# Reads of shared tables moved to PSUM and low one-hots moved to ScalarE in a three-pass graph kernel

### What does this kernel compute?

```python
# layer 0: 3125 nodes, 103125 edges sorted by dst, C = 256, H = 8 heads of 32
score = jnp.einsum('ehd,ehd->eh', q[edge_dst], k[edge_src])
score = jnp.clip(score / math.sqrt(HD), -10.0, 10.0)
ex = jnp.exp(score - smax[edge_dst])          # segment_max over dst
alpha = ex / den[edge_dst]                    # den = segment_sum(ex, edge_dst)
wv = segment_sum(alpha[:, :, None] * v[edge_src], edge_dst)
# then projection, layer norm, MLP, residuals, layer norm -> feature
# layer 1, on the same edges
z = proj_s[src] + proj_t[dst]
z = jnp.where(z >= 0, z, 0.2 * z)
e = (z @ W_attn.T)[:, 0]
denom = jax.ops.segment_sum(jnp.exp(e - m[src]), src)
msg = feature[src] * alpha[:, None]           # alpha = e_exp / denom[src]
agg = jax.ops.segment_sum(msg, dst)
out = agg @ W_fc.T + b_fc                     # then residual and layer norm
```

### What does the change do?

In pass one the exponentials (2 x 8 for each pair) are copied by VectorE from SBUF to PSUM one pair earlier than the product that reads them; the clip becomes a scalar_tensor_tensor with a table of the lower bound; and the query products go through three PSUM banks where five were used. In pass two the low one-hots of the source come from ScalarE (30 distances and 5 one-hot steps a visit) and lie tile by tile; the two narrow columns are added straight from PSUM; the attention vector is read from PSUM from the third visit on; and the product of high one-hots and exponentials is made in three steps at pairs 5, 7 and 9 where it was one step at pair 7. Semaphores that are declared or merged, and a list of them that gets shorter, are left out of the diff.

```diff
@@ -121,12 +121,13 @@
         attn_lo = sb("attn_lo", [P, C])
         attn_hi = sb("attn_hi", [P, C])
         eps = sb("eps", [P, 1])
+        floor = sb("floor", [P, 2 * H])
 
 
         ndst_f = sb("ndst_f", [P, TPAD])
         src_f = sb("src_f", [P, TPAD])
         src_hib = sb("src_hib", [P, TPAD], BF16)
-        src_lob = sb("src_lob", [P, TPAD], BF16)
+        src_lon = sb("src_lon", [P, TPAD])
         e_all = sb("e_all", [P, TPAD])
 
 
@@ -195,9 +196,9 @@
         hn = sb("hn", [P, NB, C])
         tr = sb("tr", [P, NB, KC, P])
         xt = tr
-        stats0 = sb("stats0", [P, NB, 6])
-        mv0 = sb("mv0", [P, NB, 2])
-        rstd0 = sb("rstd0", [P, 2, NB])
+        stats0 = prod[:, 2, 0:6 * NB].rearrange("p (s n) -> p s n", s=NB)
+        mv0 = prod[:, 2, 6 * NB:8 * NB].rearrange("p (s n) -> p s n", s=NB)
+        rstd0 = prod[:, 2, 8 * NB:10 * NB].rearrange("p (a s) -> p a s", a=2)
         normed = hn[:, 0]
         hn_flat = hn[:].rearrange("p s c -> p (s c)")
         src_rows = xwm_flat[:, NB * C:NB * C + TPAD].bitcast(I32).rearrange("p (b e) -> p b e", b=TB)
@@ -257,6 +258,8 @@
         px = psum("px", [P, 6, 512])
         pa = psum("pa", [P, 512])
         pn = psum("pn", [P, 512])
+        ex_bank = px[:, RING, 0:2 * FLIGHT * H].rearrange("p (j h) -> p j h", h=H)
+        attn_bank = pa[:, C:2 * C]
 
         def streamed(p):
             return p // RING % 2 == 0
@@ -514,8 +519,8 @@
         by_block = spare[:, block_at + 5 * BLOCKS + 1:block_at + 5 * BLOCKS + 3]
 
         den_at = kv_at + G * P // 2 + 16
-        lo_hot = spare_b[:, 2 * den_at:2 * den_at + G * P].rearrange("p (n j) -> p n j", j=G)
-        low_iota = spare_b[:, 0:G * P].rearrange("p (n j) -> p n j", j=G)
+        lo_hot = spare_b[:, 2 * den_at:2 * den_at + G * P].rearrange("p (j n) -> p j n", j=G)
+        lo_away = spare_b[:, 0:G * P].rearrange("p (j n) -> p j n", j=G)
         hi_at = 2 * den_at + G * P
         hi_hot = spare_b[:, hi_at:hi_at + G * W].rearrange("p (n j) -> p n j", j=G)
         iota_j = spare_b[:, hi_at + G * W:hi_at + 2 * G * W].rearrange("p (n j) -> p n j", j=G)
@@ -935,11 +940,11 @@
                     pe.wait_ge(hot_t[L], v * HALVES + p // RING + 2)
 
                 if L == 0:
-                    pe.wait_ge(mul1, v * PAIRS + p + 1)
+                    pe.wait_ge(mul1, v * PAIRS + p + 1 + FLIGHT - RING)
                 else:
                     pe.wait_ge(slots_free[1], v * PAIRS + p + 1 + PAIRS - RING)
                 for i in (0, 1):
-                    into = px[:, p % FLIGHT, i * C:i * C + width] if L == 0 else px[:, 2 * (p % RING) + i, 0:width]
+                    into = px[:, p % RING, i * C:i * C + width] if L == 0 else px[:, 2 * (p % RING) + i, 0:width]
                     for a in range(3):
                         mm = pe.matmul(into, hots_t[L][:, 2 * p + i, :], flat(visit_parts[:, bass.ds(parity, 1), a, 0:width]),
                                        start=(a == 0), stop=(a == 2))
@@ -1082,8 +1087,9 @@
             def denominators(v, g):
                 if g == 0:
                     pe.wait_ge(dv, v + 1)
+                pe.wait_ge(lo_hots, v * HALVES + g + 1 + HALVES)
                 for j in range(g * R, (g + 1) * R):
-                    mm = pe.matmul(pn[:, 0:3 * W], lo_hot[:, :, j], hi_ex[:, :, :, j].rearrange("p a n -> p (a n)"),
+                    mm = pe.matmul(pn[:, 0:3 * W], lo_hot[:, j, :], hi_ex[:, :, :, j].rearrange("p a n -> p (a n)"),
                                    start=False, stop=True, skip_group_check=True)
                 mm.then_inc(dpe, 1)
 
@@ -1351,23 +1357,53 @@
                     act.copy(target[:, s, 0:C], px[:, s, C:2 * C]).then_inc(na, 1)
 
 
-            def node_half(v):
+            def low_onehots(t0, v, h):
+
+                act.wait_ge(lo_hots, v * HALVES + h + 1)
+                act.sem_inc(act_seen, 1)
+                for j in range(h * R, (h + 1) * R):
+                    ins = act.activation(lo_away[:, j, :], iota_b[:], ACT.Abs, bias=src_lon[:, bass.ds(t0 + j, 1)])
+                ins.then_inc(lo_far, 1)
+                act.wait_ge(lo_far, v * HALVES + h + 1)
+                act.sem_inc(act_seen, 1)
+                act.wait_ge(dpe, v * HALVES + h + 1)
+                act.activation(lo_hot[:, half(h), :], lo_away[:, half(h), :], ACT.Relu, bias=1.0, scale=-1.0).then_inc(lo_hots, 1)
+
+            fetch_low, value_low = visit_registers(act, "act_low", "tile")
+
+            def node_half(v, earlier=None):
+                if earlier is not None:
+                    fetch_low(earlier)
+                    t0, = value_low()
                 for h in range(HALVES):
+                    if earlier is not None:
+                        low_onehots(t0, earlier, h)
                     node_distances(1, v, h)
                     if h:
                         node_onehots(1, v, h - 1)
                 node_onehots(1, v, HALVES - 1)
 
+            def low_half(v):
+                fetch_low(v)
+                t0, = value_low()
+                for h in range(HALVES):
+                    low_onehots(t0, v, h)
+
             def score_exps(v):
                 act.wait_ge(zs, v * len(ZS) + ZS["masked"])
                 act.wait_ge(shift_set, 3)
                 act.activation(ex_v, dots[:, 2], ACT.Exp, bias=shift[:, 0:1]).then_inc(den_ex, 1)
 
+            act.sem_inc(lo_hots, HALVES)
             node_half(0)
-            with act.Fori(0, total - 1) as u:
-                node_half(act.snap(u + 1))
-                score_exps(u)
+            node_half(1)
+            score_exps(0)
+            with act.Fori(0, total - 2) as u:
+                node_half(act.snap(u + 2), u)
+                score_exps(act.snap(u + 1))
+            low_half(visit_before(act))
             score_exps(last_visit(act))
+            low_half(last_visit(act))
 
             act.wait_ge(ev, 5)
             act.activation(e_all[:], e_all[:], ACT.Exp, bias=shift[:, 0:1]).then_inc(ea, 1)
@@ -1385,6 +1421,7 @@
             dve.memset(zeros[:], 0.0).then_inc(tables, 1)
             dve.memset(ones, 1.0)
             dve.memset(ones_row[:], 1.0)
+            dve.memset(floor[:], -CLIP)
             for i, n in enumerate((1, 2, W - EARLIEST, W - SETTLED)):
                 dve.memset(before_end[:, i:i + 1], float(n))
             dve.memset(parts[:, 0:NB, :, C:CW], 0.0)
@@ -1415,7 +1452,7 @@
             dve.wait_ge(tables, 12)
             dve.tensor_copy(src_hi[:], dst_i[:]).then_inc(tables, 1)
             dve.wait_ge(tables, 13)
-            dve.scalar_tensor_tensor(out=src_lob[:], in0=src_hi[:], scalar=float(-P), in1=src_f[:], op0=ALU.mult, op1=ALU.add).then_inc(tables, 1)
+            dve.scalar_tensor_tensor(out=src_lon[:], in0=src_hi[:], scalar=float(P), in1=src_f[:], op0=ALU.mult, op1=ALU.subtract).then_inc(tables, 1)
             dve.tensor_scalar(attn_lo[:], attn[:], SLOPE, None, ALU.mult).then_inc(tables, 1)
             dve.tensor_scalar(attn_hi[:], attn[:], 1.0 - SLOPE, None, ALU.mult).then_inc(tables, 1)
             dve.memset(e_all[:], 0.0).then_inc(tables, 1)
@@ -1549,7 +1586,7 @@
 
                 dve.wait_ge(expd[0], v * PAIRS + p + 1 + PAIRS)
                 landed(dve, 0, total, v, p)
-                dve.tensor_tensor(prod[:, p % 3].rearrange("p (j c) -> p j c", j=2), px[:, p % FLIGHT, :].rearrange("p (j c) -> p j c", j=2),
+                dve.tensor_tensor(prod[:, p % 3].rearrange("p (j c) -> p j c", j=2), px[:, p % RING, :].rearrange("p (j c) -> p j c", j=2),
                                   kv_pairs[p][:, :, 0:C], ALU.mult).then_inc(mul1, 1)
 
             def scores(v, p):
@@ -1559,14 +1596,20 @@
 
             def clipped(v, p):
                 dve.wait_ge(red1, v * PAIRS + p + 1)
-                dve.tensor_scalar(score[:, p % FLIGHT], score[:, p % FLIGHT], CLIP, -CLIP, ALU.min, ALU.max).then_inc(clp1, 1)
+                dve.scalar_tensor_tensor(out=score[:, p % FLIGHT], in0=score[:, p % FLIGHT], scalar=CLIP,
+                                         in1=floor[:].rearrange("p (j h) -> p j h", j=2), op0=ALU.min, op1=ALU.max).then_inc(clp1, 1)
+
+            def spread(v, p):
+
+                dve.wait_ge(exp1, v * PAIRS + p + 1)
+                dve.tensor_copy(ex_bank[:, pair(p)], sums_in[:, pair(p), C:C + H]).then_inc(spread_ex, 1)
 
             def messages(v, p):
 
-                dve.wait_ge(exp1, v * PAIRS + p + 1)
+                dve.wait_ge(spread_ex, v * PAIRS + p + 1)
                 dve.tensor_tensor(sums_in[:, pair(p), 0:C].rearrange("p j (h d) -> p j h d", h=H),
                                   kv_pairs[p][:, :, C:2 * C].rearrange("p j (h d) -> p j h d", h=H),
-                                  sums_in[:, pair(p), C:C + H].unsqueeze(3).broadcast_to([P, 2, H, HD]),
+                                  ex_bank[:, pair(p)].unsqueeze(3).broadcast_to([P, 2, H, HD]),
                                   ALU.mult).then_inc(slots_free[0], 1)
 
             def sums_kept(v):
@@ -1608,6 +1651,8 @@
```

(47 more changed lines are left out.)

### What does the profiler show before the change?

One profiled execution on the slowest core, in us unless ns is written; L12 is line 12 of the kernel. 1 busy time (PEld: TensorE's weight loads), 2 busy tenths in 40 slices (PEclk: granted clock), 3 DMA queues, 4 the chain that ended last, 5 costly groups with the idle time before them and its releaser, 6 DMA issues.

```text
span 3153.2 us, 54517 instructions
## 1 busy us (share of the span) xinstructions
PE 2182.0 (69%) x11461; PEld 1560.9 (50%) x11462; DVE 2215.7 (70%) x6391; ACT 1175.9 (37%) x2751; POOL 2052.3 (65%) x1970
## 2 busy tenths in 40 slices
PE   3767777767777776999555555555555554898988
PEld 1345555545555554878333333333333333777776
DVE  4568777777777777233566666666666666999998
ACT  0066666666666664444322222222222210111111
POOL 0077777777777777400577777777777773666665
PEclk9889999999999998999665556665556556999999
DMA  4577777777777777111688888888888887878876
GB/s 131 185 235 235 232 232 233 232 225 232 233 230 234 229 231 212 52 60 57 186 242 246 243 244 246 247 245 247 247 247 242 245 244 235 267 260 273 266 263 220
DMA packets 365787, 698.83 MB, mean 222 GB/s; under 512 B 77381, under 2 KB 247103, under 8 KB 365738
## 3 DMA queue, kind: packets, MB, share of 16 engines
q0 software_dynamic: 134784, 425.63, 45.8%
q1 hardware_dynamic: 220010, 255.75, 25.8%
q10 hardware_dynamic: 10944, 16.89, 1.5%
HBM read 597.23 MB, written 100.85 MB: 221 GB/s over the span
## 4 chain that ended last, share of the span: by engine, by line
POOL 38%; DMA 18%; issue 18%; PE 15%; DVE 8%; SPq 1%; POOLq 1%; ACT 1%; DVEq 1%; ACTq 0%
POOL sb_ring L823 16%; POOL sb_w L823 9%; POOL sb_parts L823 7%; POOL sb_slots L823 5%; DMA sb_slots<-kv_rows,sb_idx 4%; PE ps_px L1037 3%; PE ps_px L1048 3%; DMA sb_ring<-kv_rows,sb_idx 3%; DMA sb_ring<-proj_rows,sb_idx 2%; PE ps_px L1127 2%; DMA sb_w<-narrow_rows,sb_idx 2%; DMA sb_msg<-lo_rows 2%; PE ps_pa L1127 2%; DMA sb_xwm<-feat_rows,sb_idx 2%; PE ps_px L920 2%
## 5 line engine op out<-in xcount | busy, mean ns | idle before, releaser
L944 PE MATMUL ps_px<-sb_parts 128*128 x2430 | 530.1, 382 | 370.6 <-DVE sb_wide L1745 369.5
L944 PEld LDWEIGHTS ps_px<-sb_parts 128*128 128x128 bf16 x2430 | 286.3, 129 | 581.5 <-DVE sb_wide L1745 464.6
L823 POOL DMA_INDIRECT sb_ring<-proj_rows,sb_idx x324 | 318.0, 982 | 326.5 <-issue 324.6
L823 POOL DMA_INDIRECT sb_ring<-kv_rows,sb_idx x324 | 327.4, 1010 | 223.1 <-issue 217.9
L823 POOL DMA_INDIRECT sb_w<-narrow_rows,sb_idx x324 | 364.3, 1124 | 98.8 <-issue 92.0
L823 POOL DMA_INDIRECT sb_parts<-kv_rows,sb_idx x324 | 334.0, 1031 | 98.7 <-issue 91.7
L944 PE MATMUL ps_px<-sb_parts,sb_xwm 128*128 x2430 | 343.1, 278 | 21.2 <-DMA sb_parts<-part_rows 16.1
L957 PE MATMUL ps_pa<-sb_wide,sb_onehot 128*128 128x264 f32 x864 | 254.7, 418 | 148.9 <-DVE sb_wide L1567 132.7
L957 PE MATMUL ps_px<-sb_wide,sb_onehot 128*128 128x264 f32 x756 | 218.7, 414 | 143.9 <-DVE sb_wide L1567 141.0
L1752 DVE SCALAR_TENSOR_TENSOR sb_prod<-sb_wide,sb_attn_hi 128x256 f32<-128x256 f32 x810 | 309.9, 419 | 0.0
L1212 ACT ACTIVATE sb_parts<-sb_bits,sb_nn_tab 128x768 bf16<-128x768 int16 x135 | 126.0, 935 | 478.6 <-DMA sb_bits<-dst_short 391.4
(11 more groups left out here) (281 smaller groups left out, 4450.0 us busy)
## 6 DMA issues: line engine op xcount, KB each, us to landing
sb_bits<-dst_short SPq DMA_DIRECT2D x280, 192.0 KB, 4.8
x_edges<-sb_ring SPq DMA_DIRECT2D x54, 768.0 KB, 4.5
sb_slots<-x_edges SPq DMA_DIRECT2D x54, 768.0 KB
x_edges<-sb_slots SPq DMA_DIRECT2D x27, 768.0 KB, 5.1
sb_w<-x_edges SPq DMA_DIRECT2D x27, 768.0 KB
sb_msg<-lo_rows SPq DMA_DIRECT2D x28, 576.0 KB
kv_rows<-sb_slots ACTq DMA_DIRECT2D x25, 256.0 KB, 2.7
sb_parts<-part_rows SPq DMA_DIRECT2D x28, 193.5 KB, 4.5
```

The lines of the kernel that those rows point to most:

```text
L823: pool.indirect_dma_start(out=out[:, i, :], out_offset=None, in_=rows, in_offset=bass.IndirectOffsetOnAxis(ap=idx[:, 2 * p + i:2 * p + i + ...
L944: mm = pe.matmul(into, hots_t[L][:, 2 * p + i, :], flat(visit_parts[:, bass.ds(parity, 1), a, 0:width]), start=(a == 0), stop=(a == 2))
```

### How long did it take before?

| what | value |
|---|---|
| time, median of 3 runs | 3140.42 us |
| time of the profiled execution | 3155.14 us, span 3153.2 us |
| busy PE, DVE, POOL, ACT | 2182.0, 2215.7, 2052.3, 1175.9 us |
| chain that ended last, by engine | POOL 38%, DMA 18%, issue 18%, PE 15%, DVE 8% |
| 200 to 1200 us (inside pass one) | POOL busy 769.9 us, DVE busy 771.8 us, DMA share 0.78 |
| POOL gathers into sb_slots, pass one and pass two (162 each) | mean 990 and 985 ns |
| DVE low one-hots, L1729 (25 inside 1400 to 2560 us) | mean 2153 ns |
| DVE high one-hots times exponentials, L1733 (24) | mean 1331 ns |
| DVE message product, L1567, pass one | mean 680 to 682 ns |
| DVE dot with the attention vector, L1752 (810) | mean 419 ns |
| ACT distances of 128 columns, L1224 (810) | mean 389 ns |
| ACT distances and one-hots of 768 columns, around 2002 us | 0.94 and 0.83 us |

### What was predicted before the run?

GpSimd's issue of gathers was taken to bound passes one and two. Of the stretch 108 us go, 10 us are added after the last visit, net about 98 us, a few lost to DMA queues: 3048 us, range 3010 to 3095 us.

### What happened to the run time?

The kernel now needs 3.5% less time.

The changed kernel takes 3031.89 us in the median of eight runs (3026.01 to 3034.12), against 3140.82 us before (3133.71 to 3152.16, eight runs). The ratio is 0.9646, with a 95% interval of 0.9629 to 0.9663: faster by 109 us by the medians and 111 us by the ratio. The forecast was 3048 us in a range of 3010 to 3095 us. The two profiled executions differ by more, 121 us (spans of 3153.2 and 3032.1 us), since that of the kernel before (3155.14 us) is some 14 us above its median.

A forecast was written before the change was run, and what follows sets the result against it.

The forecast's parts named there:

- Passes bound by the issue: Passes one and two: GpSimd issues a gather in 0.95 us after a 0.30 us gap, 30 taking 37.5 us a visit.
- 108 us of stretch taken away, 46 in pass one and 62 in pass two: Gathers lengthened beyond 0.95 us by VectorE instructions: about 50 and 72 us in the passes, of which 108 us go.
- 14 us of stretch: Left in: 4 us in pass one for finishing steps, 10 us in pass two for high one-hots and their three products.
- 10 us added after the last visit: Before the denominators, ScalarE's low one-hots stand alone where VectorE took 2.2 us; 10 us put down.
- A few us lost in denser DMA queues: DMA queues, already busy 0.78, get denser as the gathers speed up; a few us lost.
- TensorE's wait at pair 10 of each visit, absorbed by the 15 pairs of slots: Pass two: the later third product holds TensorE, and VectorE for perhaps 2.5 us a visit; the 15 slots absorb it.
- ScalarE's 16 us a visit, in slack: Pass two: 30 x 0.39 + 5 x 0.83 us added, beside about 9 us of a 39 us visit, at no cost.
- The way to the other side: VectorE and TensorE lag in pass two, copy and DMA queues hold pass one: 3165 us; slower given 0.03.

### Why was the prediction right, and where its terms were off?

**The main cause.** Passes one and two are set by GpSimd's issue of gathers, 0.95 us after a gap of 0.30 us each. Before the change a gather that started while VectorE ran an instruction with two SBUF inputs and no PSUM input stood still until that instruction was near its end; the change took one input to PSUM or the instruction to ScalarE, and the gathers lost their tails. Shown by one operand: four more 1.22 us products a visit in pass two left the time at 3031.11 us with one input in PSUM and took it to 3065.98 us with both in SBUF. And by undoing: with the exponentials read from SBUF again in pass one the kernel took 3082.87 us, with the low one-hots back on VectorE 3057.34 us, with the attention vector in SBUF 3048.19 us, and with the high one-hots' product in one step 3038.06 us, where the changed kernel takes 3031.89 us. The four steps up in the ratio to the kernel before, 0.0167, 0.0092, 0.0049 and 0.0032, add to 0.0340 of the 0.0354 that the whole change brought. What is left, about 4 us, is within the intervals. The traces leave more: by the lengths of the passes the four bring back 100 of 118 us (42.6 of 52.6 in pass one), though the traced execution before was 14 us above its median. The narrow columns and the new order of the steps were not undone alone.

**Passes bound by the issue: right.** The gaps before the gathers stayed at 98.8 us for 324 of them, while the mean gather went from 1124 to 956 ns for the narrow rows and from 1031 to 952 ns for pass one's largest group. Pass one now lasts 1014.7 us from first to last start and pass two 1022.3 us, against 810 x 1.25 = 1012.5 us.

**108 us of stretch taken away, 46 in pass one and 62 in pass two: about right.** The traces show 52.6 and 65.0 us, 10 us more in all. The prediction left 14 us of stretch in; 12 us remain over the floor of the two passes.

**10 us added after the last visit: too large.** The way from pass two's last gather to pass three's first went from 42.0 to 45.0 us. ScalarE's one-hots do stand on the chain there, from 2505 to 2519 us, but before the change the loads and one-hots that pass three needs filled most of the same stretch.

**A few us lost in denser DMA queues: not seen.** From 1700 to 2400 us the DMA share rose from 0.84 to 0.87 and the rate from 245 to 261 GB/s, and the gathers still started every 1.26 us. These two terms would be 13 of the 16 us between the forecast of 3048 us and 3031.89 us. But the traces have more stretch taken away, too, and differ by 12 us more than the medians do, so this division is an estimate.

**TensorE's wait at pair 10 of each visit, absorbed by the 15 pairs of slots: right.** The third product of high one-hots made TensorE and then VectorE wait (VectorE's 2.41 us in the visit looked at), and over pass two VectorE's waits for TensorE before its sums with the gathered rows rose from 10 to 102 us. The kernel with one product has 25 us of them and is 6 to 10 us slower all the same.

**ScalarE's 16 us a visit, in slack: right, and a little less.** The 30 distances of 386 ns overlap, so with the one-hot steps they keep it busy for 13.5 us a visit. It is busy for 403 us of 700 in pass two, and no gather waits for it.

**The way to the other side (3165 us, the issues shorter but VectorE and TensorE not following): not taken.** The passes ended 2 and 10 us above the pace of the gathers, and adding 76 us of VectorE work between 1700 and 2400 us left the kernel's time where it was.

How long a gather is held follows one line: the product's end, less the gather's start, less 0.13 us. In the kernel before, 264 gathers between 500 and 1000 us and between 1700 and 2400 us are longer than 0.98 us; all of them started under such an instruction and follow the line within 0.05 us. In the changed kernel 30 in the same windows are as long, and all of them follow it. It gives 1.86 us for the low one-hots of 2.15 us (2.82 us measured for 0.95), 0.50 us for a message product (1.46), and 1.05 us for an extra product (2.00). The Trainium skill, page "SBUF — State Buffer", section "SBUF: two separate sides", says that VectorE and GpSimd share a pair of ports as an exclusive lock for a whole instruction, taken by VectorE in a 2-port mode or with two SBUF inputs; these traces agree: the gather waits for the rest of the product, and does not where one input is in PSUM. The page also says that whichever starts first holds the pair for its whole instruction, and that two SBUF inputs stand only against a GpSimd operation that reads SBUF. Here a gather did not hold the products: in the kernel before, a message product that started 0.03 us after a gather, at 708.27 us, ran its 0.69 us, and the gather its 0.95 us. Where the two start within 0.01 us of each other, as at 610.90, 866.38 and 977.28 us, the product takes 0.73 us where 0.68 is usual, and the gather keeps its 0.95 us. That a gather reads SBUF only for a moment at its start would fit all of this; it is argued from these rows, not shown.

### What carries over to other kernels?

When software-issued gathers set the pace, look in the timeline for the ones that are longer than the median and for the VectorE instruction that was running when they started; one input moved to PSUM is enough to free them. The product itself got no longer (676 ns where it had 682), but a table that changes from pair to pair costs a copy, here 0.17 us of VectorE's slack. Split what must keep two SBUF inputs into short pieces, since the hold, summed over the places where a gather can start, grows faster than the length (here 6 to 10 us for 27 products), and pay for it with waits of engines that have slack. Work for an engine with slack can be large (ScalarE +315 us here) and cost nothing but its last piece.

### What was not expected of the hardware?

Products with two SBUF inputs did not wait for a gather that was already running, but copies and clips of one SBUF tensor did, if they started late in it. The rows are of the kernel before, pass one and then the narrow columns' copy of pass two:

```profile
700.24 1.06 POOL L823 DMA_INDIRECT sb_parts<-kv_rows,sb_idx  x1 [0.30 <-issue]
...
700.52 0.12 DVE L1562 TENSOR_SCALAR sb_score<-sb_score 128x16 f32<-128x16 f32 x1
...
708.24 0.95 POOL L823 DMA_INDIRECT sb_parts<-kv_rows,sb_idx  x1 [0.30 <-issue]
708.27 0.69 DVE L1567 TENSOR_TENSOR sb_wide<-sb_slots,sb_wide 128x512 f32<-128x512 f32 x1
...
708.89 0.30 DVE L1562 TENSOR_SCALAR sb_score<-sb_score 128x16 f32<-128x16 f32 x1
...
2006.13 0.94 POOL L823 DMA_INDIRECT sb_slots<-proj_rows,sb_idx  x1 [0.30 <-issue]
...
2006.52 0.16 DVE L1750 COPY sb_low_dots<-sb_wide 128x4 f32<-128x4 f32 x1
...
2008.63 0.94 POOL L823 DMA_INDIRECT sb_ring<-proj_rows,sb_idx  x1 [0.30 <-issue]
2009.24 0.33 DVE L1750 COPY sb_low_dots<-sb_wide 128x4 f32<-128x4 f32 x1
```

A clip or copy that starts 0.28 or 0.39 us into a gather runs its 0.12 or 0.16 us; one that starts 0.65 or 0.61 us into it takes 0.30 or 0.33 us and ends with the gather, at 709.19 and 2009.57 us. It is the same for all of them: in the kernel before, each of the 33 clips between 500 and 1000 us and of the 63 copies between 1700 and 2400 us that started 0.56 to 0.79 us into a gather ended with it, within 0.02 us, and none that started in its first 0.5 us took over 0.20 us. So a gather stands in the way of such an instruction only in its last third; why is open. The change took both forms away: of 61 new clips that started as late between 500 and 1000 us, 56 kept their 0.17 us (the mean went from 185 to 167 ns), but VectorE waited for gathers then as now. With the new clip kept and only the message product's exponentials read from SBUF, the kernel took 3082.87 us: of pass one's 53 us, 43 are back by the traces and 51 by the medians, so the clip gave at most a few.
